# Routing and a scatter of token rows inside the attention stage of a convolution, attention and mixture-of-experts kernel

**Profiler page.** One profiled execution on the slowest core, in us unless ns is written; L12 is line 12 of the kernel. 1 busy time (PEld: TensorE's weight loads), 2 busy tenths in 40 slices (PEclk: granted clock), 3 DMA queues, 4 the chain that ended last, 5 costly groups with the idle time before them and its releaser, 6 DMA issues. The chain is left out here.

```text
span 996.7 us, 15103 instructions
## 1 busy us (share of the span) xinstructions
PE 814.0 (82%) x4660; PEld 554.3 (56%) x4661; DVE 578.4 (58%) x1496; ACT 344.6 (35%) x725; POOL 295.8 (30%) x340
## 2 busy tenths in 40 slices
PE   6999247889899899898998999988336999999920
PEld 5887134455566565565565565645335776666610
DVE  1445626667676585765757857420496555555557
ACT  2322011135444454544445544454101333333300
POOL 1123400011121121211211212121035777777710
PEclk9999675659978998987879988777655999999975
DMA  4110045271705516245054270000321333333369
GB/s 141 43 42 21 0 61 66 35 96 31 100 1 87 65 41 88 24 86 66 2 86 66 55 96 17 8 12 12 115 75 32 95 100 100 100 100 100 102 197 339
DMA packets 48229, 72.37 MB, mean 73 GB/s; under 512 B 7728, under 2 KB 28720, under 8 KB 47920
## 3 DMA queue, kind: packets, MB, share of 16 engines
q1 hardware_dynamic: 36912, 48.61, 25.9%
q0 software_dynamic: 6912, 18.88, 6.1%
q10 hardware_dynamic: 4352, 4.20, 1.2%
HBM read 28.15 MB, written 17.83 MB: 46 GB/s over the span
## 5 line engine op out<-in xcount | busy, mean ns | idle before, releaser
L564 ACT ACTIVATE prob<-sc 128x512 f32<-128x512 f32 x320 | 183.7, 600 | 224.3 <-PE sc L902 220.1
L668 DVE CUSTOM_DVE_ANT_0 mx<-mx,causal_row 128x512 f32<-128x512 f32 (+1 forms) x256 | 156.2, 639 | 99.5 <-PE mx L878 98.9
L528 POOL TENSOR_SCALAR_AFFINE_SELECT prob<-prob 128x512 f32<-128x512 f32 x128 | 79.9, 638 | 412.9 <-ACT prob L564 412.9
L878 PE MATMUL mx<-kst,qst 48*128 48x256 f32 (+3 forms) x512 | 172.3, 423 | 18.9 <-DMA kst<-kh 11.2
L902 PE MATMUL sc<-qst,kst 50*128 50x384 f32 (+3 forms) x512 | 155.5, 398 | 18.2 <-ACT prob L564 17.9
L902 PEld LDWEIGHTS sc<-qst,kst 50*128 50x128 f32 x512 | 83.7, 208 | 79.9 <-ACT prob L564 40.7
L878 PEld LDWEIGHTS mx<-kst,qst 48*128 48x128 f32 x512 | 91.0, 215 | 35.5 <-DMA kst<-kh 12.3
L671 DVE TENSOR_REDUCE rmax<-mx 128x2 f32<-128x512 f32 x96 | 65.4, 686 | 65.6 <-PE mx L882 65.1
L914 PE MATMUL pv<-prob,val 128*32 128x512 f32 (+3 forms) x1024 | 92.6, 509 | 0.0
L1188 POOL DMA_INDIRECT y_dram<-y,goal x72 | 71.4, 992 | 30.2 <-issue 15.2
L1421 PE MATMUL hp<-w,xgT 128*128 x288 | 80.2, 402 | 0.0
(11 more groups left out here) (187 smaller groups left out, 1360.4 us busy)
## 6 DMA issues: line engine op xcount, KB each, us to landing
qst<-qh SPq DMA_DIRECT2D x64, 128.0 KB, 4.7
kst<-kh SPq DMA_DIRECT2D x64, 128.0 KB, 6.0
at_rank<-y_dram SPq DMA_DIRECT2D x32, 256.0 KB, 8.4
xs<-xT_dram SPq DMA_DIRECT2D x8, 512.0 KB, 3.8
qst<-ql SPq DMA_DIRECT2D x32, 128.0 KB, 5.2
kst<-kl SPq DMA_DIRECT2D x32, 128.0 KB, 6.4
xf_dram<-yT SPq DMA_DIRECT2D x8, 512.0 KB, 2.9
w<-w_dram SPq DMA_DIRECT2D x2, 2048.0 KB, 10.2
```

What stands on the lines that cost most here:

```text
L528: pool.affine_select(out=blk, in_=blk, compare_op=ALU.is_ge, fill=0.0, base=0, pattern=[[0, GH], [1, P]], channel_multiplier=-1).then_inc( ...
L564: act.activation(dst, src, ACT.Exp, scale=HD ** -0.5).then_inc(exp_sb, 1)
L668: dve.tensor_tensor_reduce(mx[at % 3][:, 0:w], mx[at % 3][:, 0:w], causal_row[:, S - w:S], 1.0, NEG, ALU.add, ALU.max, rmax[:, i, half, co ...
L878: mm = pe.matmul(bank[:, k * w:(k + 1) * w], stacked(qst[p], v + k, KROWS, i * P, (i + 1) * P), stacked(kst[p], v + k, KROWS, 0, w), start ...
```

**Old kernel.**

| what | before |
|---|---|
| median of three runs | 999.88 us |
| the profiled execution: its own time / its span | 998.68 us / 996.7 us |
| busy TensorE / VectorE / ScalarE / GpSimd | 82% / 58% / 35% / 30% |
| 300 to 400 us (attention): TensorE, VectorE, GpSimd busy, granted clock | 92.4, 67.1, 18.1 us, 0.90 |
| 800 to 850 us (tiles): TensorE, VectorE, GpSimd busy, granted clock | 48.2, 26.5, 38.2 us, 1.00 |
| 970 to 997 us (sum): TensorE, VectorE busy, share of the DMA engines | 0, 19.5 us, 0.96 |

**Task.**

```python
router_probs = jax.nn.sigmoid(xf @ router_w.T)            # 4096 tokens, 8 experts
top_w, sel = jax.lax.top_k(router_probs, 2)
top_w = top_w / (top_w.sum(axis=-1, keepdims=True) + 1e-20)
h = jnp.einsum('td,edw->etw', xf, W1e)                    # 256 -> 256
a = jnp.square(jax.nn.relu(h))
y = jnp.einsum('etw,ewd->etd', a, W2e)                    # 256 -> 256
out = t + sum over the two chosen experts of top_w * y
```

**Change tried.** Each batch's best two experts and the place of every token in a region for its choice and expert are computed while attention runs, by short operations on VectorE and six small matmuls. GpSimd scatters each token's row, with the token's number in a 257th column, twice to DRAM by 128 rows. After attention a short chain makes the table of tiles; the rest of each region's last tile is padded with spare rows. The expert program then takes 39 tiles for each choice, 78 in all, unrolled, each loaded by one plain transfer of 128 consecutive rows; GpSimd only scatters the results. The first choice's results are loaded and added during the tiles of the second. The weights of the experts are loaded in attention's last full step.

```diff
+KT = NTOK // P + E - 1
+DW = D + 1
+CAP = NTOK + P
+ROWS_FREE = TOPK * E * CAP
+FREE = KT - NTOK // P
+ROWS = ROWS_FREE + FREE * P
+YROWS = NTOK + (E + FREE) * P
...
+            for s in range(FREE):
+                at = ROWS_FREE + s * P
+                sp.dma_start(keep["rows"][at:at + P], spare_rows[:, s, :]).then_inc(keep["free_in"], 16)
...
+            def scatter(f, tiles):
+
+                pool.wait_ge(slot_sb, f + 1)
+                pool.wait_ge(tok_col, f + 1)
+                pool.wait_ge(xf_sb, ST * (f + 1))
+                for i in tiles:
+                    for k in range(TOPK):
+                        pool.indirect_dma_start(keep["rows"], bass.IndirectOffsetOnAxis(ap=sloti[f % 2][:, k, i:i + 1], axis=0),
+                                                xf[:, i, :], None).then_inc(scattered, 16)
 
             def step(b, p, finishes, attends, values, makes):
                 f, m = b - 1, b + 2
@@ -537,16 +574,24 @@
                     if g == 2 and finishes:
                         stand(pool, fn_step, 2 * ST * (f + 1), keep["passed"])
                         rsqrt(frs[:], fmv[:, :, 1], LN_EPS, fn_rs, f)
+                    if g == 0 and b >= 2:
+                        scatter(b - 2, (0, 1))
                     if attends:
-                        causal(b, g)
+                        causal(b, g, ((4, 0),))
+                    if g == 0 and b >= 2:
+                        scatter(b - 2, (2, 3))
...
+            scatter(B - 1, range(ST))
...
+                    if k == after_unit["logits"] and finishes:
+                        act.wait_ge(lg_done, f + 1)
+                        after(act, pick_sb, f)
+                        act.activation(rprob.rearrange("p t e -> p (t e)"), pm[0][:, 0:ST * E], ACT.Exp, scale=-1.0
+                                       ).then_inc(lg_sb, 1)
...
+            act.wait_ge(keep["free_in"], 16 * FREE)
...
+            def pick_best(f, k):
+                src = left if k else rprob
+                top = best[:, k, f * ST:(f + 1) * ST]
+                if k == 0:
+                    dve.wait_ge(lg_sb, f + 1)
+                    then(dve.tensor_scalar(rprob, rprob, 1.0, None, ALU.add))
+                    then(dve.reciprocal(rprob, rprob))
+                    after(dve, rank_done, f)
+                then(dve.tensor_reduce(top, src[:], AX.X, ALU.max))
+                then(dve.tensor_tensor(tied, src[:], over_e(top), ALU.is_equal))
+                then(dve.tensor_tensor(tied, tied, keep["first"][:].unsqueeze(1).broadcast_to([P, ST, E]), ALU.mult))
+                then(dve.tensor_reduce(lead[:], tied, AX.X, ALU.max))
+                ins = dve.tensor_tensor(pick[:, k], tied, over_e(lead[:]), ALU.is_equal)
+                if k == 0:
+                    then(ins)
+                    then(dve.scalar_tensor_tensor(left, pick[:, 0], -2.0, rprob, ALU.mult, ALU.add))
+                else:
+                    ins.then_inc(pick_sb, 1)
+
+            def place_rows(f):
+                dve.wait_ge(pick_sb, f + 1)
+                then(dve.tensor_reduce(picked[:], pick[:].rearrange("p k t e -> p k e t"), AX.X, ALU.add))
+                dve.tensor_tensor(cum[(f + 1) % 2][:], cum[f % 2][:], picked[:], ALU.add).then_inc(cum_sb, 1)
+                dve.wait_ge(rank_done, f + 1)
+                RK = pm[0][:, 64:64 + TOPK * ST * E].rearrange("p (k t e) -> p k t e", k=TOPK, t=ST)
+                then(dve.tensor_tensor(place[:], RK, basec[:].unsqueeze(2).broadcast_to([P, TOPK, ST, E]), ALU.add))
+                then(dve.tensor_tensor(place[:], place[:], pick[:], ALU.mult))
+                then(dve.tensor_reduce(slotf[:], place[:], AX.X, ALU.add))
+                after(dve, scattered, 16 * TOPK * ST * (f - 1))
+                dve.tensor_copy(sloti[f % 2][:], slotf[:]).then_inc(slot_sb, 1)
...
+                    if k == after_unit["pick0"] and finishes:
+                        pick_best(f, 0)
+                    if k == after_unit["pick1"] and finishes:
+                        pick_best(f, 1)
+                    if k == after_unit["place"] and finishes:
+                        place_rows(f)
...
+            def rank(f):
+
+                pe.wait_ge(pick_sb, f + 1)
+                pe.wait_ge(lg_sb, f + 1)
+                after(pe, cum_sb, f)
+                RK = pm[0][:, 64:64 + TOPK * ST * E].rearrange("p (k t e) -> p k t e", k=TOPK, t=ST)
+                pe.matmul(RK, before[:], pick[:], start=True, stop=False, skip_group_check=True)
+                for s in range(1, ST):
+                    pe.matmul(RK[:, :, s:ST], ones, pick[:, :, 0:ST - s], start=False, stop=False, skip_group_check=True)
+                pe.matmul(RK, ones, cum[f % 2][:].unsqueeze(2).broadcast_to([P, TOPK, ST, E]), start=False, stop=True,
+                          skip_group_check=True).then_inc(rank_done, 1)
...
+        def pad(eng, k):
+
+            for e in range(E):
+                at = eng.value_load(keep["free_row"][0:1, k, e:e + 1], min_val=(k * E + e) * CAP, max_val=(k * E + e) * CAP + NTOK)
+                eng.dma_start(keep["rows"][bass.ds(at, P)], spare_rows[:, e, :]).then_inc(pads_in, 16)
 
         @block.sync
         def _(sp):
-            sp.dma_start(w1[:], io["w1"].rearrange("(c p) n -> p c n", p=P)).then_inc(w_in, 16)
-            sp.dma_start(w2[:], io["w2"].rearrange("(e c p) d -> p e c d", p=P, c=WC)).then_inc(w_in, 16)
+            sp.wait_ge(spare_set, 3)
+            sp.wait_ge(keep["scattered"], 16 * TOPK * NT)
+            pad(sp, 0)
+            sp.wait_ge(keep["free_in"], 16 * FREE)
+            sp.wait_ge(pads_in, 16 * TOPK * E)
+
+            def load_sum(k, c):
+
+                src = keep["y"][k][TT * c * P:TT * (c + 1) * P].rearrange("(t p) d -> p t d", p=P)
+                sp.dma_start(yg[k][:, TT * c:TT * (c + 1)], src).then_inc(y_in[c], 16)
+
+            for s in range(TILES):
+                k, j = divmod(s, KT)
+                r = s % RING
+                if s >= RING:
+                    sp.wait_ge(y_out[r], 16 * (s // RING))
+                at = sp.value_load(keep["row"][0:1, k, j:j + 1], min_val=0, max_val=ROWS - P)
+                sp.dma_start(xg[r][:], keep["rows"][bass.ds(at, P)]).then_inc(x_in[r], 16)
+                c = s - FIRST_SUM - RING
+                if 0 <= c < NSUM:
+                    if c == 0:
+                        for i in range(RING):
+                            sp.wait_ge(y_out[i], 16 * uses(RING, i, KT))
+                    load_sum(0, c)
             for i in range(RING):
-                sp.wait_ge(y_out[i], 16 * (SLOT_TILES // RING))
-            results = io["y"][0:TOPK * NTOK].rearrange("(k t p) d -> p k t d", p=P, k=TOPK)
-
-            def load(c, r):
-
-                for k in range(TOPK):
-                    src = results[:, k, TT * c:TT * (c + 1)] if isinstance(c, int) else results[:, k, bass.ds(TT * c, TT)]
-                    sp.dma_start(yg[k][r], src).then_inc(y_in[r], 16)
-
-            for c in range(SUMS):
-                load(c, c)
-            with sp.Fori(1, NSUM // SUMS) as i:
-                for r in range(SUMS):
-                    stand(sp, sum_sb, TT * (SUMS * i + r - SUMS + 1), keep["passed"])
-                    load(SUMS * i + r, r)
+                sp.wait_ge(y_out[i], 16 * uses(RING, i, TILES))
+            sp.wait_ge(sum_step, NT)
+            for c in range(NSUM):
+                load_sum(1, c)
...
+            pool.memset(spare_rows[:, 0:E // 2, 0:D], 0.0).then_inc(spare_set, 1)
+            for s in range(TILES):
+                k = s // KT
+                pool.wait_ge(y_sb, s + 1)
+                pool.indirect_dma_start(keep["y"][k], bass.IndirectOffsetOnAxis(ap=xg[s % RING][:, D:DW].bitcast(U32), axis=0),
+                                        y[s % YRING][:], None).then_inc(y_out[s % RING], 16)
 
...
+            pad(act, 1)
...
+                    if j >= YRING:
+                        i = j - YRING
+                        dve.wait_ge(y_out[i % RING], 16 * (i // RING + 1))
+                    dve.tensor_copy(y[j % YRING][:], YP[j % 2][:, 0:D]).then_inc(y_sb, 1)
+                c = s - FIRST_SUM - RING - 4
+                if 0 <= c < NSUM:
+                    dve.wait_ge(y_in[c], 16)
+                    for t in range(TT * c, TT * (c + 1)):
+                        add_up(0, t)
+                        added += 1
+            for t in range(added, NT):
+                if t % TT == 0:
+                    dve.wait_ge(y_in[t // TT], 16)
+                add_up(0, t)
```

More of the change, by code:

```diff
@@ L10 @@
+import math
 from contextlib import ExitStack
@@ L349, in attention_program @@
         fst, fmv, frs = sb("fst", [P, ST, 6]), sb("fmv", [P, ST, 2]), sb("frs", [P, ST])
-        xf = yT[:].rearrange("p c (i d) -> p (c i) d", d=D)
+        xf = xh
         xfT = attT
+        cum, best, tokid = keep["cum"], keep["best"], keep["tokid"]
+        rprob, left, tied = (keep["stats"][:, i * ST * E:(i + 1) * ST * E].rearrange("p (t e) -> p t e", t=ST) for i in range(3))
```

(197 more changed lines are left out.)

243 lines of the change are left out of this document (79 added, 164 removed).

**Effect.** New time over old: 1.0347, so slower.

The changed kernel takes 1032.56 us (median of four runs, 1032.48 to 1032.72) against 998.97 us for the kernel before (now four runs): ratio 1.0347, 95% interval 1.027 to 1.0423. It is slower by 34 us where 13 us less was forecast.

The account below looks back on a forecast made before the run. Three parts in series: TensorE-bound attention, VectorE-led routing, expert tiles with the final sum; the change acts on the joints. 1000 - 17 (routing) + 0 (tiles) - 12.5 (sum) + 16 (attention) gives 987 us, range 965 to 1010.

Parts of the forecast that it names:

- Tiles: Expert tiles: 72 at 2.64 us take 190 us; 78 at the undisturbed pace of 2.44 also 190, nothing won.
- Routing joint: Between the last logits' copy and first expert transpose: 51 us before, 34 us left after the change, 17 us saved.
- The eight pads: Routing stretch after attention: eight pads on each of two queues, 8 us of the 34 us that remain.
- Sum: Last landing to end, 39 us: half the reads gone before, 8 of 12 MB stay, 26 us, 12 to 13 saved.
- Attention and its start: Attention pays for routing work placed in it: 12 us over eight batches, with the start 16 us lost.
- ScalarE's wait at the start: Start of attention: ScalarE waits for seven spare-row stores, 4 us.
- The eight batches: Attention: VectorE's chained steps, TensorE's stop for the picks and GpSimd's scatters cost 1.5 us per batch, 12 us in all.
- The strongest way to the other side: Picks stall TensorE 4 to 5 us in every batch and pads cost double: 1022 us; slower overall got 0.17.

**Why the prediction was wrong.**

The main cause of the slowdown is one instruction's place. The rewritten TensorE loop loads each tile's expert number into a register between one tile's second transposes (ap) and the next tile's first expert matmuls (hp), where the kernel before loaded the next tile's number behind hp. There nothing covers it, since the matmuls' address needs the register. TensorE stood for 0.41 us in every tile, its weight load for 0.64 us. With the load put behind hp in the changed kernel, nothing else touched, it took 991.64 us in place of 1032.56; 38 of these 41 us lie in the tiles. With the load done twice it took 1085.64 us in one run. The kernel before with its load moved ahead of hp took 1025.46 us, against 996.45 for the kernel before measured beside it.

With the load behind hp the whole change comes to 991.64 us against 996.45, half a per cent faster, and lies 5 us from the 987 us that were forecast. So the forecast missed the kernel that was built, by the place of this load, and was near for the kernel without that fault. Part of that nearness is luck, as two of the points below show.

Point by point:

- **Tiles: 78 at 2.44 us, nothing won or lost.** This is the step that failed. The 2.44 us came from six tiles of the kernel before that GpSimd had not disturbed, with hp starting right behind ap. It was carried over to a loop whose instruction order is another, and the cost of the load's new place was put at nothing without a reason. Measured: 2.91 us for each, and 42.5 us more for the stage. The idea behind the step held in part: with the load behind hp, TensorE sets the pace for 55 tiles, 2.31 us from hp to hp and busy 50.0 of 50 us. Then the additions of the first choice's results, which the change put among the tiles, hold VectorE, and sixteen tiles take 2.85 us each. The mean from the first hp to the last is 2.44 us. That it equals the forecast figure is luck: a quicker pace and a slower one, neither of them forecast, make it up. The stage is then 197.0 us, 4.3 more than before for six more tiles.
- **Routing joint, from the last logits to the first tile: 17 us saved.** Measured 12.0. The chain was read right in kind (short VectorE steps 0.2 us apart, scatters 1.27 us apart), but a program boundary was left out.
```profile
L317 POOLq DRAIN  x1: 15642/15642/15642, 734.5 to 734.5; - x1
```

```profile
743.90 0.96 POOL L565 DMA_INDIRECT rows_dram<-xh,sloti  x1 [0.30 <-issue]
750.40 0.95 POOL L1306 MEMSET spare_rows<- 128x1024 f32 x1 [5.55 <-POOLq L317]
...
752.65 8.85 SPq L1270 DMA_DIRECT2D rows_dram<-spare_rows  x8
```

  The eight pads (the spare rows that fill up each region) took 8.85 us on SyncE's queue, forecast 8.
- **Sum, from the last landing to the end: 12 to 13 us saved.** Measured 11.9, with half of the reads done during the tiles. The price of the additions there was not in the forecast. By the rows of the run with the load behind hp it is about 9 us (sixteen tiles of 2.85 us in place of 2.31); in the changed kernel the exposed load hid it.
- **Attention and its start: 16 us lost.** Measured 14.8. ScalarE's wait at the start for the stores of the spare rows was put at 4 us; with that wait alone moved to its first exponential the kernel took 6.0 us less. The eight batches were put at 12 us, and 8.8 are left for them, so two misses cancel. In these, TensorE's wait for the picks of the best experts, ahead of the five small matmuls that rank them, is the visible part, 8.0 us in five batches (waits from 262 to 645 us), 1.6 each, against the 1.5 us forecast for everything in a batch:

```profile
PE pm L1116 <- DVE pick L775: 8.0, 5, 1.6
```

  What shares the remaining time was not tried.
- **The strongest way to the other side, 1022 us,** came nearer to the measured time than the forecast, by luck: it rests on picks that stall TensorE by 4 to 5 us in every batch (1.6 measured) and on pads that cost double (8.85 us against 8), and neither happened.

So three of four terms hold within about 5 us, and one that was set to zero was 42.5 us.

**What to carry to other kernels.**

When a matmul's address comes from a register, load that register at least one group of matmuls ahead: right ahead of its use it is bare time (0.60 us of a 2.91 us tile here), while behind a group of about 1 us it cost TensorE nothing. A per-tile pace read from an old trace holds only for the old order of instructions, so compare what stands between the matmuls, register instructions included, before carrying it over. When a wait's weight load says "issue" and the matmul names an engine whose result belongs to another tile, trust neither until the instruction order or a run tells them apart. And when a stall is removed, look again at the work that it hid: here the additions among the tiles came to about 9 us.

**What the runs showed of the hardware.**

- Loads of a register ahead of a matmul don't overlap each other: with one, the weight load sat idle for 0.64 us, with two, for 1.29 us. The load's own record on TensorE's sequencer was 0.30 us at the median, and its two companions 0.15 and 0.02 us. The Trainium skill ("DMA: Bandwidth & Descriptors", "Latency and other measured facts") gives about 600 ns as the floor of a `tensor_load`: the record is half of that, the idle time is near it.
- The same load behind four running matmuls (1.03 us) left 0.28 us of idle time on the weight load ahead of the next group and none on TensorE.
- At the boundary of two programs GpSimd's DRAIN instruction ended 5.3 us after its last indirect transfer (744.9 to 750.1), and all engines went on together at 750.3 us.
- Freed of GpSimd's gathers and of the exposed load, fp32 tiles of twelve matmuls and transposes passed every 2.31 us on the mean of 55, at granted clock 1.00, less than the 2.44 us of the six undisturbed tiles of the kernel before.
